# Two cross-attention layers on one core: the last group of heads in two rounds

### What is the reference?

```
q = (x @ Wq) as 20 heads of 16;  k = (ctx @ Wk);  v = (ctx @ Wv)   (1024 keys)
probs = softmax(q k^T / sqrt(16))
out = (probs @ v) @ Wo + bo + x
```

### What was edited?

The last group is done in two rounds of four steps. A step takes two heads (first heads 0 and 1, then 2 and 3) and two key tiles, so that there are still four score matmuls, four exponentials and four value matmuls a step. The four value products fill the four column strips of the bank as head 0, head 1, head 0, head 1, and the two strips of a head have to be added at the end. This and the transpose are done by one matmul with `fold` = [identity; identity] (128 x 64) in plain fp32, in the place of a transpose.

- The negated maxima of the last group come in two parts: "neg" 9 for heads 0 and 1, "neg" 10 for heads 2 and 3, which the first score matmul of step 76 waits for. The last maxima stand in step 70 of the plan (before: 68), "neg" 10 in step 73.
- The first round's bank is copied by DVE (`copy_first_heads`), folded on PE (`turnA`) and divided on DVE during the second round.
- All of `PLAN`, `BANKS` and the places of the extra units are new, and values may lie more than one step behind. The number of matmuls, maxima and exponentials is the same; an extra unit is no longer split over steps.

```diff
-    X_AT = {... 61: ("neg", 8), 62: ("fin", 2), 69: ("neg", 9), 70: ("fin", 3), 72: ("finC", 4), 74: ("finC", 5),
-            77: ("finC", 6), 79: ("finC", 7)}
+    X_AT = {... 61: [("neg", 8)], 62: [("fin", 2)], 68: [("neg", 9)], 70: [("fin", 3)], 71: [("finC", 4)], 73:
+            [("finC", 5), ("neg", 10)], 74: [("finC", 6)], 78: [("finC", 7), ("turnA",)]}
...
-            "2m301mmv", "m10m32mmmv", "m03m21mv", "m3102mmv", "2mm1a0mm3b", "mm1320mv", "3210vx", "3210xv", "0132v", "3012xv", "0123v",
-            "1203x", "v1023v", "2130v", "0132xv", "0231v", "xv"]
+            "0m21m3vm", "0321mvm", "0mm132abm", "3m021xv", "30mm12vm", "1mmm0x3m2mvv", "0321x", "3201", "032xvxv1", "2103xv", "2103",
+            "3v012v", "2301", "12xx30vvv", ""]
...
+    ROUND = NKT // 2
+    NEG_END = [(g + 1) * UNITS for g in range(NG - 1)] + [NM - UNITS // 2, NM]
...
+    def tile_of(t, c):
+        g, kt = t // NKT, t % NKT
+        return (c, kt) if g < NG - 1 else (kt // ROUND * PAIRS + c % 2, kt % ROUND * 2 + c // 2)
...
-                    m = pe.transpose(ps[:, bank, j * P:(j + 1) * P], o_raw[:, (2 * h + j) * P:(2 * h + j + 1) * P], ident_f[:, :])
+                    m = pe.matmul(ps[:, bank, j * HALF:(j + 1) * HALF], o_raw[:, (2 * h + j) * P:(2 * h + j + 1) * P], fold[:, :], start=True, stop=True)
...
+            def turn_first_heads():
+                pe.wait_ge(fold_ready, 1)
+                pe.wait_ge(first_copied, 1)
+                bank = free_bank(("turnA",))
+                for j in range(TB):
+                    m = pe.matmul(ps[:, bank, j * HALF:(j + 1) * HALF], o_first[:, j * P:(j + 1) * P], fold[:, :], start=True, stop=True)
+                m.then_inc(first_mm, 1)
...
+            def copy_first_heads():
+                dve.wait_ge(pv_mm, STEPS - ROUND)
+                dve.tensor_copy(o_first, ps[:, bank_of["pv", NG - 1], :]).then_inc(first_copied, 1)
...
                 if m % (GH * NKT) == 0:
                     pe.wait_ge(m_in, (g + 1) * 32)
+                if m == GH * (STEPS - ROUND):
+                    pe.wait_ge(m_in, (NG + 1) * 32)
```

More of the change, by code:

```diff
@@ L130, in place_all @@
                     m += 1
-                elif c == "x" and t == X_STEPS[X_AT[t]][0]:
-                    placed(X_AT[t], int(next(banks)))
+                elif c == "x":
+                    placed(next(extras), int(next(banks)))
                 elif c in "vb":
-                    if v % NKT == 0:
-                        placed(("pv", v // NKT), 6)
+                    if v == 0 or output_of(v) > output_of(v - 1):
+                        placed(("pv", output_of(v)), PV_BANKS[output_of(v)])
                     v += 1
@@ L371, in max_rows @@
                 sp.wait_ge(mT_copied, g + 1)
+                if g >= NG - 1:
+                    n = UNITS // 4
+                    for side, (r0, _) in enumerate(SIDES):
+                        rows = QS[(NG - 1) % BUF][r0 + STK:r0 + STK + 2, g - NG + 1, :].bitcast(F32).rearrange("a (q n) -> a q n", q=TB)
+                        sp.dma_start(rows, mT[side * n:(side + 1) * n, :]).then_inc(m_in, 16)
+                    return
                 for side, (r0, _) in enumerate(SIDES):
@@ L418, in _ @@
                 g, kt = t // NKT, t % NKT
[L419 to L424 removed]
+                for u in X_AT.get(t - 1, ()):
+                    if u[0] == "fin":
+                        store_out(u[1])
                 if t == NKT:
@@ L427, in _ @@
                     load_weight(sp, wo1, w_o1, P, wo1_in)
-                if t in X_AT and X_AT[t][0] == "neg":
-                    max_rows(X_AT[t][1])
+                for u in X_AT.get(t, ()):
+                    if u[0] == "neg":
+                        max_rows(u[1])
                 if t in O_STEP:
@@ L581, in _ @@
             pool.wait_ge(vs_ready, 1)
+            pool.tensor_tensor(fold[:, :], ident_f[:, 0:HALF], ident_f[:, HALF:P], ALU.add).then_inc(fold_ready, 1)
             stage_v(0)
@@ L591, in _ @@
                     weight_low(WO1)
-                if t in [n for n in NEG_STEP if n >= 0]:
-                    neg_parts(NEG_STEP.index(t))
-                if t in X_AT and t == X_STEPS[X_AT[t]][-1]:
-                    u = X_AT[t]
-                    if u[0] in ("k", "q") and split_no[u] >= POOL_FROM:
-                        lower_part(u)
-                    elif u[0] == "fin" and u[1] < TB - 1:
+                for g, last in enumerate(NEG_STEP):
+                    if t == last:
+                        neg_parts(g)
+                for u in X_AT.get(t, ()):
+                    if u[0] == "fin" and u[1] < TB - 1:
                         final(u[1])
@@ L691, in copy_mT @@
                     act.wait_ge(m_in, g * 32)
-                act.copy(mT[:, :], ps[0:UNITS, bank_of["neg", g], 0:P]).then_inc(mT_copied, 1)
+                n = UNITS if g < NG - 1 else UNITS // 2
+                act.copy(mT[0:n, :], ps[0:n, bank_of["neg", g], 0:P]).then_inc(mT_copied, 1)
             def exp(m):
@@ L767, in leave @@
                     take_v(u)
-                elif u[0] == "neg" and u[1] < NG - 1:
+                elif u[0] == "neg" and u[1] < NG:
                     copy_mT(u[1])
@@ L783, in _ @@
                         exp(GH * (t + 1) + h)
-                    if h == X_AFTER.get(t, GH) - 1 and t in X_AT and t == X_STEPS[X_AT[t]][-1]:
-                        leave(X_AT[t])
+                    for u in X_LEAVES.get(GH * t + h, ()):
+                        leave(u)
                 if t == WO1_AT:
@@ L1388, in values @@
                 pe.wait_ge(exp_done, GH * t + GH)
+                o = output_of(t)
+                first, last = t == 0 or output_of(t - 1) < o, t == STEPS - 1 or output_of(t + 1) > o
                 if kt == 0:
                     pe.wait_ge(v_staged, g + 1)
-                    free_bank(("pv", g))
-                for h in range(GH):
-                    m = pe.matmul(ps[2 * D1 * h:2 * D1 * (h + 1), bank_of["pv", g], cols], VS[:, g % 2, kt, h, :],
-                                  probs[t % 3][:, h, cols], start=(kt == 0), stop=(kt == NKT - 1 and half != 0))
+                if first:
+                    free_bank(("pv", o))
+                for c in range(GH):
+                    h, kt = tile_of(t, c)
+                    m = pe.matmul(ps[2 * D1 * c:2 * D1 * (c + 1), bank_of["pv", o], cols], VS[:, g % 2, kt, h, :],
+                                  probs[t % 3][:, c, cols], start=first, stop=(last and half != 0))
                 if half != 0:
```

166 lines of the change are left out of this document (95 added, 71 removed), and 26 rows, old and new, of tables (BANKS, PLAN).

### Where does the old version spend its time?

How to read it: one execution, slowest core, us unless ns; L and a number is a source line. 1 busy time by engine, 2 the same in 40 slices (tenths; PEclk the granted TensorE clock), 3 DMA queues, 4 the chain that set the end, 5 groups by cost and what they waited for, 6 DMA issues and landing times.

```text
span 320.5 us, 6083 instructions
## 1 busy us (share of the span) xinstructions
PE 308.1 (96%) x2086; PEld 166.4 (52%) x2086; DVE 259.9 (81%) x456; ACT 228.9 (71%) x468; POOL 77.8 (24%) x97
## 2 busy tenths in 40 slices
PE   7999999999999999999999999999999999999995
PEld 6678888876766634333344343334433453443335
DVE  1469899889986899998999899998999988893213
ACT  3556456543445797889878988888898877878982
POOL 6055157360434310010013100130441016101030
PEclk9999999999999999999999999999999999999999
DMA  7960007859946831471723817329065010110102
GB/s 228 322 200 0 2 2 199 246 142 179 225 127 204 183 80 54 95 107 52 125 60 76 126 42 124 75 68 125 27 124 92 37 50 30 57 33 26 38 30 83
DMA packets 20193, 32.79 MB, mean 102 GB/s; under 512 B 5539, under 2 KB 9667, under 8 KB 20163
## 3 DMA queue, kind: packets, MB, share of 16 engines
q1 hardware_dynamic: 19075, 31.27, 42.2%
q10 hardware_dynamic: 1088, 1.14, 1.2%
HBM read 20.63 MB, written 11.61 MB: 101 GB/s over the span
## 4 chain that ended last, share of the span: by engine, by line
PE 72%; ACT 9%; DVE 7%; issue 4%; DMA 4%; SPq 3%; POOL 1%; ACTq 0%; POOLq 0%; DVEq 0%
PE ps L1393 19%; PE ps L1370 13%; PE ps L1381 13%; PE ps L1221 10%; PE ps L1042 8%; ACT probs L701 4%; SPq L347 2%; ACT probs_last L701 2%; DVE mx L906 2%; PE ps L1108 2%; DMA QS<-mT 1%; DMA rec_rows<-recs 1%; PE ps L1168 1%; PE ps L1148 1%; DMA QS<-q_parts 1%
## 5 line engine op out<-in xcount | busy, mean ns | idle before, releaser
L906 DVE TENSOR_REDUCE mx<-ps 128x1 f32<-128x512 f32 x298 | 186.1, 683 | 16.3 <-PE ps L1370 14.6
L701 ACT ACTIVATE probs<-ps 128x512 f32<-128x512 f32 x216 | 113.5, 610 | 22.2 <-PE ps L1381 20.9
L1370 PE MATMUL ps<-KS,QS 48*128 48x512 f32 x256 | 77.9, 450 | 2.2 <-ACT probs L701 1.2
L1381 PE MATMUL ps<-QS,KS 50*128 50x512 f32 x256 | 72.1, 440 | 1.6 <-DMA QS<-mT 0.4
L1393 PE MATMUL ps<-probs,VS 128*32 128x512 f32 (+1 forms) x552 | 60.3, 511 | 0.3 <-ACT probs L701 0.3
L701 ACT ACTIVATE probs_last<-ps 128x512 f32<-128x512 f32 x104 | 54.8, 611 | 6.7 <-PE ps L1381 6.2
L1370 PEld LDWEIGHTS ps<-KS,QS 48*128 48x128 f32 x256 | 35.0, 184 | 36.8 <-DVE mx L906 16.2
L1381 PEld LDWEIGHTS ps<-QS,KS 50*128 50x128 f32 x256 | 33.9, 184 | 33.3 <-ACT probs L701 13.5
L1393 PE MATMUL ps<-probs_last,VS 128*32 128x512 f32 (+1 forms) x256 | 29.0, 524 | 0.0
L507 POOL CAST neg_p<-neg 128x16 fp32r<-128x16 f32 x10 | 2.1, 211 | 110.0 <-DVE neg L916 104.3
L683 ACT CAST parts<-ps 128x512 fp32r<-128x512 f32 (+1 forms) x18 | 10.5, 584 | 19.6 <-PE ps L1221 19.4
(11 more groups left out here) (186 smaller groups left out, 440.5 us busy)
## 6 DMA issues: line engine op xcount, KB each, us to landing
KS<-k_parts SPq DMA_DIRECT2D x48, 128.0 KB, 4.7
k_parts<-parts SPq DMA_DIRECT2D x8, 512.0 KB, 3.5
QS<-q_parts SPq DMA_DIRECT2D x48, 64.0 KB, 5.0
raw_rows<-o_raw SPq DMA_DIRECT2D x9, 256.0 KB, 2.0
q_parts<-parts SPq DMA_DIRECT2D x4, 512.0 KB, 3.9
cs<-in_ctx_dram SPq DMA_DIRECT2D x2, 768.0 KB, 9.3
KS_last<-k_parts SPq DMA_DIRECT2D x12, 128.0 KB, 4.6
xs<-in_x_dram SPq DMA_DIRECT2D x2, 640.0 KB, 6.3
```

The lines of the kernel that those rows point to most:

```text
L701: act.activation(probs[t % 3][:, h, :], ps[:, bank_of["s", m], :], ACT.Exp, scale=float(D1) ** -0.5).then_inc(exp_done, 1)
L906: dve.tensor_reduce(mx[:, g % BUF, u:u + 1], ps[:, bank_of["m", n], :], AX.X, ALU.max).then_inc(max_done, 1)
L1370: pe.matmul(ps[:, bank, :], QS[g % BUF][rows, pair, qt * P:(qt + 1) * P], KS[g % BUF][rows, pair, half * 512:half * 512 + 512], start=True ...
L1381: pe.matmul(ps[:, bank, :], KS[g % BUF][rows, h // 2, kt * P:(kt + 1) * P], QS[g % BUF][rows, h // 2, :], start=True, stop=True).then_inc( ...
```

### How long did it take before?

| | us |
|---|---|
| median of 3 runs | 323.3 (323.12 to 323.32) |
| span of the profiled execution | 320.5 |
| PE busy / DVE busy / ACT busy in it | 308.1 / 259.9 / 228.9 |
| `EARLY` until the first score matmul of step 0 | 107.3 |
| steps 0 to 56 of the plan | 107.3 to 255.2 |
| steps 57 to 68, the last with maxima | 255.2 to 289.8 |
| steps 69 to 79, without maxima | 289.8 to 311.5 |
| behind the last exponential | 311.5 to 320.5 |

### Faster or slower?

Change in run time: -1.2%.

| | before | after |
|---|---|---|
| median of the first comparison | 323.3 us | 319.8 us (317.9 to 320.8) |
| ratio, first comparison (4 runs each) | | 0.988 (0.984 to 0.992) |
| ratio, second comparison (12 and 35 runs; e1 below) | | 0.987 (0.984 to 0.990) |
| span of the profiled execution | 320.5 us | 319.1 us |

Ratios count only the executions within 1.5% of the fastest of the same kernel; medians given in us count all. The changed kernel is 1.2 to 1.3% faster, about 4 us. The spans of the two profiles differ by only 1.4 us. Two things hide the rest. The profile of before is one of its shorter executions: in the second comparison the spans of before at full clock have a median of 321.4 us. And the changed kernel's profile has a stretch at half clock near 112 us.

The account below looks back on a forecast made before the run. PE and DVE were taken to bound steps 0 to 56, PE steps 57 to 68, then ACT. Terms -2.0 - 1.3 + 1.3 + 0.2 = -1.8 us gave span 318.7 and time 321.5 us; range 317.9 to 325.0.

Parts of the forecast that it names:

- rival 1: The denser packing pays in full, PE deciding everywhere: A is 4.8 us gained, 318.7 us in all; chance 0.19.
- A: Steps 0 to 56, new order: fewer PE slots and runs; 2.0 us gained, between 4.8 gained and 1.0 lost.
- B: Steps 57 to 71: eight maxima moved out to steps 69 and 70; step 71's exponentials end 1.3 us earlier.
- What bounds the kernel: PE priced by slots from start to start; PE and DVE near their limit in steps 0 to 56, then PE, then ACT.
- Rival 3: Steps 0 to 56: the denser order gives nothing, A is 0; 323.5 us, no difference; chance 0.15.
- C: Steps 72 to 79: two ACT stalls for one; 1.3 us lost, between 0.5 and 2.5 lost.
- the first stall: Before step 72: scores wait behind the values of step 71, leaving ACT idle for 1.6 us.
- The second term: Before step 76: "neg" 10's copy waits behind group 8's inverted sums; ACT stalls 0.7 us, the chain taking 10.3 us.
- D: The fold behind the last exponential: four plain fp32 matmuls for four transposes; 0.2 us lost, between 0 and 0.5.
- The time around the span: The runs' time above the profiled span, 323.3 against 320.5 us: 2.8 us, kept unchanged for the forecast.
- Rival 2: Maxima's copy behind group 8's inverted sums decides; DVE bounds steps 0 to 71, A and B are 0; 324.8 us; chance 0.24.

Follow-up runs that it names:

- e1: The changed kernel again with no edit; 319.8 us, ratio to before 0.987.
- e7: Changed kernel with SP's loads of the pieces of groups 0 to 6 and POOL's products of them three steps later; 315.4 us, ratio to before 0.972.
- e9: Kernel before with only e7's edit (SP's loads of the pieces and POOL's products three steps later); 321.9 us, ratio 0.995.
- e11: Kernel before without eight of the last group's maxima matmuls and their reductions, in steps 57 to 67; 323.8 us in one execution.
- e6: Changed kernel with e5's edit, and "neg" 10 transposed in step 72 and copied ahead of the inversion of group 8's sums; 323.2 us, ratio 0.994.
- e12: Changed kernel with the edits of e6 and e7, and step 74's last score matmul ahead of the values of step 73; 315.3 us, ratio 0.974.
- e5: Changed kernel with the values of step 71 behind the scores of step 72 in PE's order; 322.8 us, ratio 0.992.
- e4: Changed kernel with the order and banks of before in steps 0 to 9; 321.4 us, ratio 0.994.
- e2: Changed kernel with the order and banks of before in steps 0 to 56; 321.7 us, ratio to before 0.996.

### Why was the prediction right, and where it was not?

The time lay in the range and the sign was right; 321.5 was forecast and 319.8 came, below the forecast's own 320.2 to 322.7 and nearer to rival 1's 318.7. That it came so close is in good part luck. Between the first two profiles A is 0.9 us lost where 2.0 gained were forecast, and B is 3.9 gained where 1.3 were: errors of 2.9 and 2.6 us that cancel. By its own steps:

**What bounds the kernel** held for PE's price from start to start, in slots. It gives the length of stage B after to half a microsecond, and of A the difference (4.3 us by the count below, 4.6 measured), though not the length: from the first score matmul of step 0 to that of step 57's order e7 took 142.3 us where the count gives 132. That DVE is the bound beside PE in steps 0 to 56 didn't hold. The chain of work that ended last says it most plainly. Its line of shares for steps 57 to 71, before and in e7:

```profile
by line: PE ps L1393 30.3%; PE ps L1381 22.6%; PE ps L1370 16.0%; PE ps L1221 13.9%; DVE mx L906 6.2%; issue 3.8%; ACT probs L701 3.3%; ACT probs_last L701 3.3%; ACT o_raw L708 0.7%; PE ps L1251 0.5%; ACTq L700 0.1%; ACTq L691 0.0%; ACTq L7
```

```profile
by line: PE ps L1462 38.8%; PE ps L1446 22.8%; PE ps L1431 22.3%; PE ps L1097 15.2%; PE ps L1299 0.6%; PE ps L1302 0.6%; issue 0.0%
```

The same line for stage A, in e9 and e7, where it stands on PE for 78% and 84% and on DVE for less than 5%:

```profile
by line: PE ps L1394 33.2%; PE ps L1371 22.4%; PE ps L1382 21.5%; issue 5.5%; ACT probs L702 5.2%; ACT probs_last L702 4.7%; DVE mx L907 2.6%; DMA QS<-mT 1.3%; PE ps L1252 0.9%; DVE mx L905 0.8%; ACT o_raw L709 0.6%; SPq L374 0.5%; ACT wo1h
```

```profile
by line: PE ps L1462 36.3%; PE ps L1446 24.8%; PE ps L1431 21.3%; DMA raw_rows<-o_raw 4.3%; DVE mx L937 4.0%; DMA sums<-raw_rows 3.2%; issue 2.0%; PE ps L1299 1.3%; ACT probs L732 1.2%; ACT o_raw L739 0.9%; DVE recs L978 0.4%; ACT V L704 0.
```

**A** was put at 2.0 us, between 4.8 gained and 1.0 lost. Counted again from the tables, by the same rule, the two orders have 254 and 240 slots in 76 and 71 runs, so they save 14 slots and 5 runs, 14 x 0.24 + 5 x 0.19 = 4.3 us and not 4.8. With the clock at rest and SP's wait mended A is 4.6 us (5.0 by PE's score matmuls, 147.3 - 142.3), all that the slots save: rival 1's mechanism. In the kernel as it was changed two things the prediction had not seen took a good part back: SP's late DMAs, and the falls of the clock. The step that was mis-sized is the share of PE's saving that reaches the clock, "somewhat less than a third" of DVE's waits. These are the windows of stage A, before and in e7 (columns as above; DVE's busy time is the third of the five):

```profile
107.99:253.12 145.13, 140.96 (x1048) 57.75 (x1047) 136.48 (x227) 123.91 (x246) 21.73 (x35) 1.00 0.46 85
```

```profile
108.68:248.63 139.95, 138.49 (x1048) 58.59 (x1047) 134.60 (x227) 123.31 (x246) 21.83 (x36) 1.00 0.48 88
```

DVE's idle time fell from 8.7 to 5.4 us, by half of its waits, and its busy time by 1.9 us besides, though its 227 instructions are the same. Here "DVE's 138.6 stay" fails. Only 0.7 us of it is shorter rows (151.1 us added up before, 150.4 in e7). The rest is overlap: reductions that follow each other start every 0.60 us while a row lasts 0.67, so the same work shows less busy time the fewer waits break it up. DVE's busy time was no lower bound.

Rival 3 did not come: PE at 52% of weight loads was the engine that decided. The Trainium skill (Trainium Kernel Development and Optimization, Performance Expectations) calls matmul busy time a bad metric for how near a kernel is to its limit and the weight loads' share a good one. The first half agrees with the traces, where the busy share told nothing (96% before and after); the second misled here.

**B** was mis-sized: 3.8 to 3.9 us instead of 1.3, or 3.4 (39.2 to 35.8) from the prediction's own zero, the first score matmul of step 57's order; both are beyond the end of 3.2. The step that failed is "at the same 95%". The count of PE's work, 35.1 us, was right to 0.5. From 250.0 us, where step 57 begins on PE in e7, to the last score matmul of step 71 it is 35 us, with no wait in it. The order before had 14% of its chain on DVE and ACT, the new one has nothing there. That the moving of maxima, rather than a better order, brought this is not shown: e11 says that taking eight of them out does nothing by itself.

**C** held in its size: 1.1 us lost where 1.3 were predicted, the first stall to 0.02 us. The second term had the wrong cause. The gap of about 0.7 before step 76 did not come; 0.55 us came before the end of step 74, from PE's order, and the chain over the sums, timed to 0.15 us, held nothing up in the changed kernel. That the total fits is partly luck. Nor are the two stalls all of C: e6 and e12 removed them and kept the time.

**D** was 0.4 us where 0.2 was taken, inside its ends. The step to the first division held, 2.31 us for 2.11; the other 0.2 came behind it. By their rows the folds took 1.02 us against 0.63 for the transposes, a factor 1.6. From start to start, by the next matmul on PE, it is 312.15 - 311.32 = 0.83 us against 313.51 - 313.12 = 0.39, a factor 2.1:

```profile
312.15 0.39 PE L1320 MATMUL ps<-wo1h,KS_last 128*128 128x320 f32 x1
```

```profile
313.51 0.39 PE L1272 MATMUL ps<-wo1h,KS_last 128*128 128x320 f32 x1
```

(The first is the changed kernel's, the second that of before.) By the Trainium skill (TensorE: Matmul & The Clock Gate, Terms) the transpose mode is four times as fast for FP32, so half the columns should take twice as long, an estimate with which the trace agrees.

**The time around the span** was taken as 2.8 us. In the executions whose span and time are both known it is mostly 1.7 to 1.9 us (in e1's profiled execution, a span of 317.5 and a time of 319.3). The median of 323.3 belongs to a span near 321.5, not to the profile's 320.5: the profile that every term was read from was a short execution, and the comparison of two single profiles was off by 1 us from the start.

Rival 2's chain over the sums ended at 10.15 us, yet it held nothing up in the changed kernel and became the limit only in e5. What the rival said of steps 0 to 71 failed: A and B were not 0, and B's gain alone is over three times the loss of C.

### What carries over to other kernels?

Price a matmul stream from start to start, by slots in which the two sides of the array are filled, and count what an edit does to slots and not to instructions: eight maxima matmuls, seven of which stand beside others, cost 0.5 us together, and fourteen slots and five runs fewer went with 4.6 us. When a stage gets faster, look at every DMA queue that it shares with work that waits: a transfer whose lateness was just hidden becomes the wait that counts, and here moving one queue's wait behind two small transfers took another 4.4 us off, about as much as the whole change had given, where on the old order it gave 1.0 to 1.5. Where several executions of a kernel spread, read the granted clock of each first, since a difference of 4 us was 5.4 at full clock.

### What did the runs show of the hardware?

I had not expected that so short a wait of PE would go with a loss of the clock. In e4 PE was busy for 1.74 of the 3.5 us before 170.0, with its longest wait at 1.76 us, and then had 1.2 GHz in the place of 2.4 until 176.9. From step 24's first exponential to step 40's it took 42.4 us, in e7 39.6: 2.8 us, more than the wait itself. The falls near 112 us cost 1.6 us when they lasted 3.4 us (steps 0 to 9 in 24.8 us against e7's 23.2) and 3.0 us when they lasted 6.8 (e12). They are not like the fall in e4: PE's rows show it busy for 3.4 to 3.5 of the 3.5 us before each of them. They stand in nine of the fourteen profiles, in eight of the nine with the new order of the first steps and in one of the five with the old (e2). So they go with that order, but what decides whether they come is open: only e4 was aimed at it, with one profile, and its time holds the fall near 170 us instead.
